# Late sums gathered chunk by chunk: join, norm and application of each chunk ahead of the splits

## The chip, the cores and the metric

The kernel runs on one core of one Trainium2 chip. The metric is the device time in microseconds (us), the median of several executions.

## The reference, cut to what matters

Two transformer layers with layer norms after each part (post-norm). The change lies between the first layer's experts and the second layer's attention.

```python
x = _layernorm(x + _L0_attn_ref(x, ...))
x = _layernorm(x + _L0_ffn_ref(x, ...))    # 14 routed experts (top 2) and 2 shared ones
x = _layernorm(x + _L1_attn_ref(x, ...))   # q, k, v with low-rank additions to q and v, 16 heads of 8
x = _layernorm(x + _L1_ffn_ref(x, ...))    # weights and activations rounded in blocks to 4 bits
```

x has 4 rows of 1,024 tokens with 128 channels. The second line ends as

```python
routed_out = jnp.einsum('end,ne->nd', routed, masked)      # two experts per token, with their gates
return (routed_out + shared).reshape(B, T, D)
def _layernorm(x, axis=-1, eps=1e-05):
    m = jnp.mean(x, axis=axis, keepdims=True)
    v = jnp.var(x, axis=axis, keepdims=True)
    return (x - m) / jnp.sqrt(v + eps)
```

and the third begins with

```python
qkv = (x @ w_qkv + b_qkv).reshape(Bb, Nn, 3, H, HD).transpose(2, 0, 3, 1, 4)
q = q + jnp.einsum('bhnr,rd->bhnd', jnp.einsum('bhnd,dr->bhnr', q, a_q), b_q) * LORA_SCALE   # v alike
```

## The kernel before, in words

The activations stay in SBUF as `act`, 32 tiles of 128 tokens x 128 channels. A chunk is four tiles (512 tokens); there are eight. The experts have worked in two groups of 16 tiles: `GROUP` is 16, `LATE` is 4, the first chunk of the second group. When `stage_heads` (L1568) begins, the first half of `act` is complete and normed. The second half still lacks the routed experts' sums: they lie in memory, two for each token, with gates.

`stage_heads` does two things. It finishes the second half, and it turns every chunk into queries, keys and values of the second layer. Each engine runs its own list of instructions in order; semaphores tie the lists together.

- **GpSimd** issues 32 gathers (`fetch`, L1758), one for each tile and each of the two picks, through a ring of 8 buffers: gather n waits for join n - 8. Then it fills `keys` with -1 (L1773), and then it computes the last of three bf16 terms of chunks 4 to 7 (`last_term`, L1764).
- **VectorE** first folds the low-rank weights (L1827 to L1839). Then for each gather it does a `join` (L1798: act += gate x sum), first all tiles of pick 0, then those of pick 1; between the joins, `split` of chunks 0 to 3 (L1785). After the last join `norm_rest` (L1814) computes mean and deviation of all sixteen tiles and applies them to three tiles of each chunk, ScalarE (L1735) to the fourth.
- **TensorE** transposes a chunk (`turn`, L1669), and projects it (`project`, L1676): queries and keys, then values by tile with their bias.
- **ScalarE** copies the turned chunk out of PSUM (`keep_x`, L1719), then queries, keys and values (`keep_projected`, L1723).
- **split(c)** on VectorE makes three bf16 terms of queries and keys that together hold an f32: a cast of `full` (first term), the rest, a cast of the rest (second term), and for chunks 0 to 3 also the last term.
- **SyncE** stores the six terms of a chunk to memory (`store`, L1652; two transfers). Behind the stores of chunks 0 to 3 it loads the first pair of heads (`load_pair`, L1546, twelve transfers), for which `keys` must be filled, and then stores chunks 4 to 7.

Turns of chunks 4 to 7 wait for the norm (`vector_normed`, `scalar_normed`). `full` and `terms` have two buffers each: chunk c + 2 waits until c's terms are made (`full`) or stored (`terms`, semaphores `terms_out`). The attention stage begins when all engines have reached the end of the block. Its VectorE takes maxima for some 650 us; nothing of it is edited.

Of the kernel before, what the change touches and what calls it, by code (L numbers as in the profile page):

```python
# [1567 lines left out]
def stage_heads(nc, a, act, vals, queries, keys, q_dram, k_dram, terms_out, pair_in):  # L1568


    queries, keys = queries[:, :, 0, :], keys[:, :, 0, :]
    FETCHES = PICKS * GROUP
    with ExitStack() as ctx:
# [51 lines left out]
        v_kept = s.sem("v_kept")  # L1625
        high_ready = s.sem("high_ready")
# [8 lines left out]
        OFF_VECTOR = 3  # L1635

        def wait_for_terms(eng, c):
            if c < LATE:
                eng.wait_ge(early_terms, c + 1)
            else:  # L1640
                eng.wait_ge(late_terms, c - LATE + 1)
# [25 lines left out]
        def _(pe):  # L1667
# [37 lines left out]
            for c in range(CHUNKS):  # L1705
                if 2 <= c + 1 < CHUNKS and c + 1 != LATE:
                    turn(c + 1)
                project(c)
                if c + 1 == LATE:
                    turn(LATE)  # L1710

        @block.scalar
        def _(sc):
# [22 lines left out]
            def norm_rest():  # L1736
                sc.wait_ge(var_ready, 1)
                sc.activation(rstd[:, :], rstd[:, :], ACT.Sqrt).then_inc(std_ready, 1)
                sc.wait_ge(shift_ready, 1)
                for c in range(LATE):  # L1740
                    t = TPC * c + OFF_VECTOR
                    sc.activation(act[:, GROUP + t, :], act[:, GROUP + t, :], ACT.Identity, bias=shift[:, t:t + 1],
                                  scale=rstd[:, t:t + 1]).then_inc(scalar_normed, 1)
# [4 lines left out]
            for c in range(CHUNKS):  # L1748
                keep_projected(c)
                if c == LATE - 1:  # L1750
                    norm_rest()
                    keep_x(LATE)
                if 2 <= c + 2 < CHUNKS and c + 2 != LATE:
                    keep_x(c + 2)

        @block.gpsimd
        def _(pool):
            def fetch(n):  # L1758
                wait_count(pool, joined, n - FETCH_RING + 1)
                pool.indirect_dma_start(fetched[:, n % FETCH_RING, :], None, a["late_sums"],  # L1760
                                        bass.IndirectOffsetOnAxis(slot_row[:, n:n + 1], 0)
# [11 lines left out]
            pool.memset(keys[:, :, :], -1.0).then_inc(keys_set, 1)  # L1773
            for c in range(LATE, CHUNKS):
# [6 lines left out]
        def _(dve):  # L1781
            chain = Chain(dve, dve_step)

            def split(c):
                row, slot = divmod(c, 2)  # L1785
                dve.wait_ge(full_ready, 2 * c + 2)
                wait_count(dve, terms_out[slot], ROW_STORES * row)
                chain(dve.tensor_copy(terms[:, slot, 1:5:3, :], full[:, slot, :, :]))
# [3 lines left out]
                if c < LATE:  # L1792
# [4 lines left out]
            def join(n):  # L1797
                k, t = divmod(n, GROUP)  # L1798
# [973 lines left out]
```

## Time and profile before

| | us |
|---|---|
| median of 3 runs | 1314.85 |
| lowest and highest | 1312.91, 1321.15 |
| the profiled execution | 1316.29 |
| its span | 1314.5 |
| TensorE, VectorE, ScalarE, GpSimd busy | 1084.0, 1070.6, 833.0, 319.5 |
| `stage_heads`, from its first to the next stage's first instruction | 348.57 to 432.30 |

The profile is of one execution. In a timeline row the first number is the start in us from the beginning of the span, the second the length, then engine, line, operation, output <- input with shapes; "x8" means that eight such instructions are merged, and a bracket gives the idle time before and what ended it. PE is TensorE, DVE VectorE, ACT ScalarE, POOL GpSimd, SPq the queue of transfers that SyncE issues.

### The profile page before, as it was taken

To read this page: it belongs to the slowest core of one execution; us is meant where nothing else is said; L and a number is where in the kernel's file an instruction comes from. 1 tells how busy PE (TensorE), PEld (TensorE's weight loads), DVE (VectorE), ACT (ScalarE), POOL (GpSimd) and SP (SyncE) were. 2 spreads that over 40 slices of the span, in tenths; PEclk is the share of its full clock that TensorE was granted. 3 is DMA by queue.
4 is the path that set the end of the run, shared out by engine and by line. 5 is a ranking of instruction groups with operands and counts; after the bars stand their busy time and mean duration, and the time that the engine had idled before them with its cause. 6 is when DMAs were issued, how large, how long until landed. Compare 5 with 4: busy or idle time off the path is not lost. (4 is left out here: it accounts for less than half of the span.)

```text
span 1314.5 us, 23844 instructions
## 1 busy us (share of the span) xinstructions
PE 1084.0 (82%) x7186; PEld 457.6 (35%) x7186; DVE 1070.6 (81%) x1488; ACT 833.0 (63%) x1638; POOL 319.5 (24%) x327
## 2 busy tenths in 40 slices
PE   6864678988667499999999999999999988846884
PEld 1344546777444022222222222222222211434664
DVE  3798798856665789999898998989989979277987
ACT  2315657866423078888788887878878878343443
POOL 3864586426273300000000000000000000013430
PEclk9985789988688589999899998999989988567997
DMA  8500013435233200101001000010100220100002
GB/s 297 159 1 18 22 39 92 136 103 137 67 121 102 65 18 26 32 26 28 24 25 29 25 28 24 26 29 24 30 22 28 68 65 9 36 2 0 1 0 65
DMA packets 79982, 67.38 MB, mean 51 GB/s; under 512 B 12272, under 2 KB 66576, under 8 KB 79888
## 3 DMA queue, kind: packets, MB, share of 16 engines
q1 hardware_dynamic: 75216, 57.68, 15.1%
q0 software_dynamic: 4096, 8.40, 2.2%
q8 instruction: 41, 0.67, 0.2%
q14 instruction: 53, 0.43, 0.1%
q10 hardware_dynamic: 576, 0.20, 0.1%
HBM read 37.10 MB, written 28.87 MB: 50 GB/s over the span
## 5 line engine op out<-in xcount | busy, mean ns | idle before, releaser
L2183 DVE TENSOR_REDUCE at_peak<-at_score_ps 128x2 f32<-128x1024 f32 x512 | 603.4, 1221 | 58.9 <-PE at_score_ps L2033 54.3
L2124 ACT ACTIVATE at_weights<-at_key_ps 128x512 f32<-128x512 f32 x1024 | 532.4, 602 | 124.6 <-PE at_key_ps L2056 114.2
L2056 PE MATMUL at_key_ps<-queries,keys 50*128 50x512 bf16 x1024 | 319.3, 396 | 34.7 <-ACT at_weights L2124 26.5
L2069 PE MATMUL at_out_ps<-at_weights,at_values 128*32 128x512 f32 x2048 | 287.8, 635 | 0.7 <-ACT at_weights L2124 0.7
L2033 PE MATMUL at_score_ps<-keys,queries 48*128 48x512 bf16 x1024 | 265.7, 402 | 19.5 <-DVE at_peak L2183 12.6
L2056 PEld LDWEIGHTS at_key_ps<-queries,keys 50*128 50x128 bf16 x1024 | 78.0, 95 | 383.8 <-ACT at_weights L2124 346.5
L1999 POOL TENSOR_TENSOR at_level<-at_top,at_unit 128x16 bf16<-128x16 f32 x32 | 7.1, 222 | 391.6 <-DVE at_top L2174 391.6
L2033 PEld LDWEIGHTS at_score_ps<-keys,queries 48*128 48x128 bf16 x1024 | 57.5, 95 | 100.2 <-DVE at_peak L2183 83.6
L1022 POOL DMA_INDIRECT expert_rows<-ex_h_pack,ex_slot_row x64 | 75.1, 1173 | 30.9 <-issue 18.9
L1990 POOL COPY at_values<-vals 128x128 f32 (+1 forms) x32 | 9.3, 291 | 235.2 <-PE at_out_ps L2069 235.2
L2069 PEld LDWEIGHTS at_out_ps<-at_weights,at_values 128*32 128x32 f32 x2048 | 41.0, 110 | 62.7 <-issue 56.4
L1228 ACT ACTIVATE ex_hidden<-ex_up_ps,ex_tile_scale 128x256 f32<-128x256 f32 x92 | 38.6, 470 | 36.0 <-PE ex_up_ps L1139 35.8
L1137 PE MATMUL ex_up_ps<-ex_rows_ch,ex_w_half 128*128 128x128 f16 x184 | 42.9, 239 | 17.3 <-issue 11.3
L1343 DVE COPY ex_rows_ch<-ex_rank_ps 128x512 f16<-128x512 f16 x46 | 19.4, 421 | 32.7 <-PE ex_rank_ps L1106 31.5
L1152 PE MATMUL ex_down_ps<-ex_w_half,ex_hidden_hi 128*128 x184 | 43.3, 239 | 2.9 <-DVE ex_hidden_lo L1318 1.8
L1318 DVE SCALAR_TENSOR_TENSOR ex_hidden_lo<-ex_hidden,ex_tile_scale,ex_hidden_hi 128x256 f16<-128x256 f32 x92 | 40.4, 480 | 5.8 <-ACT ex_hidden_hi L1242 5.7
L203 PE MATMUL ra_qkv_ps<-ra_x_ch,ra_w_qkv 128*128 128x512 f32 x48 | 33.4, 784 | 12.8 <-ACT ra_q L278 4.4
L1153 PE MATMUL ex_down_ps<-ex_w_half,ex_hidden_hi 128*128 x184 | 43.5, 239 | 0.1
L1033 POOL DMA_INDIRECT ex_fetched<-expert_sums,ex_slot_row x32 | 31.3, 977 | 50.3 <-DMA expert_sums<-ex_sums 36.7
L1139 PE MATMUL ex_up_ps<-ex_rows_ch,ex_w_half 128*128 128x128 f16 x184 | 42.9, 239 | 0.0
L1242 ACT ACTIVATE ex_hidden_hi<-ex_hidden,ex_tile_scale 128x256 f16<-128x256 f32 x92 | 41.7, 500 | 1.5
L1154 PE MATMUL ex_down_ps<-ex_w_half,ex_hidden_lo 128*128 x184 | 42.4, 233 | 0.0
(341 smaller groups left out, 1718.1 us busy)
## 6 DMA issues: line engine op xcount, KB each, us to landing
keys<-k_terms SPq DMA_DIRECT2D x192, 32.0 KB
queries<-q_terms SPq DMA_DIRECT2D x192, 32.0 KB
expert_rows<-moe_blank SPq DMA_DIRECT2D x2, 2944.0 KB, 16.3
expert_sums<-ex_sums SPq DMA_DIRECT2D x46, 128.0 KB
ex_rows<-expert_rows SPq DMA_DIRECT2D x22, 256.0 KB
heads_out<-at_out_sb SPq DMA_DIRECT2D x128, 32.0 KB, 1.6
q_terms<-hd_terms SPq DMA_DIRECT2D x8, 384.0 KB, 3.0
k_terms<-hd_terms SPq DMA_DIRECT2D x8, 384.0 KB, 3.5
```

Of the source, the lines that this page charges most:

```text
L1022: pool.indirect_dma_start(rows_dram[g], at_slots(g, k, t), h_pack[:, GROUP * g + t, :, :].rearrange("p h c -> p (h c)"), None).then_inc(ro ...
L1137: pe.matmul(out, weights_of(e, 0, k), rows_ch[:, n % 3, j, 0, :], start=True, stop=False)
L1139: mm = pe.matmul(out, weights_of(e, 1, k), rows_ch[:, n % 3, j, 0, :], start=False, stop=True)
L1152: pe.matmul(out, hidden_hi[:, u % 4, k, cols], weights_of(e, 2, k), start=first, stop=False)
L1153: pe.matmul(out, hidden_hi[:, u % 4, k, cols], weights_of(e, 3, k), start=False, stop=False)
L1154: mm = pe.matmul(out, hidden_lo[:, u % 4, k, cols], weights_of(e, 2, k), start=False, stop=last)
L1242: last = sc.activation(by_tile(hidden_hi[:, u % 4, :, :], j), by_tile(hidden[:, u % 4, :, :], j), ACT.Copy, scale=d.scale[:, g, 1, 2 * i + ...
L2033: mm = pe.matmul(score_ps[half][:, hh, :], queries[at:at + STACK, slot, qt * P:(qt + 1) * P], keys[at:at + STACK, slot, half * CHUNK:(half ...
L2056: pe.matmul(key_ps[at % BANKS][:, :], keys[lines, slot, kt * P:(kt + 1) * P], queries[lines, slot, half * CHUNK:(half + 1) * CHUNK], start ...
L2069: mm = pe.matmul(out_ps[at:at + VCOLS, :], values[:, slot % 2, kt, hh, :], weights[:, kt % 2, hh, half * CHUNK:(half + 1) * CHUNK], start= ...
L2124: sc.activation(weights[:, kt % 2, hh, half * CHUNK:(half + 1) * CHUNK], key_ps[at % BANKS][:, :], ACT.Exp).then_inc(tile_used, 1)
L2183: dve.tensor_reduce(peak[:, slot, half, :, qt:qt + 1], score_ps[half][:, :, :], AX.X, ALU.max).then_inc(peak_done, 1)
```

## The change

The gathers' order becomes chunk by chunk: both picks of chunk 4's tiles, then of chunk 5's, and so on (`late_tile`). VectorE handles a late chunk in one go (`arrive`: eight joins, norm, application to two tiles, ScalarE to the other two), and the order of its list is arrive 0, split 0, arrive 1, splits 1 and 2, arrive 2, splits 3 and 4, arrive 3, splits 5 to 7. The first cast of each split moves to ScalarE (`keep_high`), ahead of ScalarE's norm work. VectorE fills `keys` as its first instruction. TensorE turns each chunk one ahead except the last. The last term of chunk 7 moves from GpSimd to VectorE.

```diff
         LOADS = 7
-        OFF_VECTOR = 3
+        OFF_VECTOR = 2
+        PER_CHUNK = PICKS * TPC
+        NORM_BEHIND = (0, 1, 3, 5)
+        def late_tile(n):
+            c, rest = divmod(n, PER_CHUNK)
+            k, t = divmod(rest, TPC)
+            return k, TPC * c + t
         def wait_for_terms(eng, c):
-            if c < LATE:
-                eng.wait_ge(early_terms, c + 1)
+            if c < LATE or c == CHUNKS - 1:
+                eng.wait_ge(early_terms, min(c, LATE) + 1)
             else:
                 eng.wait_ge(late_terms, c - LATE + 1)
...
             pe.wait_ge(cleared, 1)
             pe.wait_ge(w_ready, 1)
             for c in range(CHUNKS):
-                if 2 <= c + 1 < CHUNKS and c + 1 != LATE:
+                if 2 <= c + 1 < CHUNKS - 1:
                     turn(c + 1)
                 project(c)
-                if c + 1 == LATE:
-                    turn(LATE)
+                if c + 1 == CHUNKS - 1:
+                    turn(c + 1)
         @block.scalar
         def _(sc):
...
                 sc.activation(vals[:, slot * TPC:(slot + 1) * TPC, 8 * row:8 * (row + 1), :]
                               .rearrange("p k q d -> p k (q d)"), v_ps[slot][:, :, :], ACT.Copy).then_inc(v_kept, 1)
-            def norm_rest():
-                sc.wait_ge(var_ready, 1)
-                sc.activation(rstd[:, :], rstd[:, :], ACT.Sqrt).then_inc(std_ready, 1)
-                sc.wait_ge(shift_ready, 1)
-                for c in range(LATE):
-                    t = TPC * c + OFF_VECTOR
-                    sc.activation(act[:, GROUP + t, :], act[:, GROUP + t, :], ACT.Identity, bias=shift[:, t:t + 1],
-                                  scale=rstd[:, t:t + 1]).then_inc(scalar_normed, 1)
+            def keep_high(c):
+                sc.wait_ge(full_ready, 2 * c + 2)
+                wait_count(sc, terms_out[c % 2], ROW_STORES * (c // 2))
+                sc.activation(terms[:, c % 2, 1:5:3, :], full[:, c % 2, :, :], ACT.Copy).then_inc(top_ready, 1)
+            def norm_chunk(c):
+                sc.wait_ge(var_ready, c + 1)
+                at = slice(TPC * c, TPC * (c + 1))
+                sc.activation(rstd[:, at], rstd[:, at], ACT.Sqrt).then_inc(std_ready, 1)
+                sc.wait_ge(shift_ready, c + 1)
+                for t in range(TPC * c + OFF_VECTOR, TPC * (c + 1)):
+                    last = sc.activation(act[:, GROUP + t, :], act[:, GROUP + t, :], ACT.Identity,
+                                         bias=shift[:, t:t + 1], scale=rstd[:, t:t + 1])
+                last.then_inc(scalar_normed, 1)
             keep_x(0)
             keep_x(1)
             sc.wait_ge(w_ready, 1)
             for c in range(CHUNKS):
                 keep_projected(c)
-                if c == LATE - 1:
-                    norm_rest()
-                    keep_x(LATE)
-                if 2 <= c + 2 < CHUNKS and c + 2 != LATE:
+                keep_high(c)
+                if c in NORM_BEHIND:
+                    norm_chunk(NORM_BEHIND.index(c))
+                if 2 <= c + 2 < CHUNKS:
                     keep_x(c + 2)
         @block.gpsimd
         def _(pool):
             def fetch(n):
                 wait_count(pool, joined, n - FETCH_RING + 1)
+                k, t = late_tile(n)
+                at = k * GROUP + t
                 pool.indirect_dma_start(fetched[:, n % FETCH_RING, :], None, a["late_sums"],
-                                        bass.IndirectOffsetOnAxis(slot_row[:, n:n + 1], 0)
+                                        bass.IndirectOffsetOnAxis(slot_row[:, at:at + 1], 0)
                                         ).then_inc(fetch_in[n % FETCH_RING // 2], 16)
             def last_term(c):
...
             pool.wait_ge(slots_in, 16)
             for n in range(FETCHES):
                 fetch(n)
-            pool.memset(keys[:, :, :], -1.0).then_inc(keys_set, 1)
-            for c in range(LATE, CHUNKS):
+            for c in range(LATE, CHUNKS - 1):
                 last_term(c)
             for finished in a["finished"]:
...
             def split(c):
                 row, slot = divmod(c, 2)
-                dve.wait_ge(full_ready, 2 * c + 2)
-                wait_count(dve, terms_out[slot], ROW_STORES * row)
-                chain(dve.tensor_copy(terms[:, slot, 1:5:3, :], full[:, slot, :, :]))
+                dve.wait_ge(top_ready, c + 1)
                 chain(dve.tensor_tensor(rest[:, slot, :, :], full[:, slot, :, :], terms[:, slot, 1:5:3, :],
                                         ALU.subtract))
                 dve.tensor_copy(terms[:, slot, 0:6:5, :], rest[:, slot, :, :]).then_inc(high_ready, 1)
-                if c < LATE:
+                if c < LATE or c == CHUNKS - 1:
                     dve.wait_ge(high_ready, c + 1)
                     dve.tensor_tensor(terms[:, slot, 2:4, :], rest[:, slot, :, :], terms[:, slot, 0:6:5, :],
                                       ALU.subtract).then_inc(early_terms, 1)
             def join(n):
-                k, t = divmod(n, GROUP)
+                k, t = late_tile(n)
                 dve.wait_ge(fetch_in[n % FETCH_RING // 2], 32 * (n // FETCH_RING + 1))
                 if k > 0:
-                    dve.wait_ge(joined, n - GROUP + 1)
+                    dve.wait_ge(joined, n - TPC + 1)
                 dve.scalar_tensor_tensor(out=act[:, GROUP + t, :], in0=fetched[:, n % FETCH_RING, :],
-                                         scalar=gate[:, n:n + 1], in1=act[:, GROUP + t, :],
+                                         scalar=gate[:, k * GROUP + t:k * GROUP + t + 1], in1=act[:, GROUP + t, :],
                                          op0=ALU.mult, op1=ALU.add).then_inc(joined, 1)
-                if n > GROUP:
-                    statistics(t - 1)
-            def statistics(t):
-                dve.wait_ge(joined, GROUP + t + 1)
-                dve.bn_stats(stats[:, t, :], act[:, GROUP + t, :]).then_inc(chain.sem, 1)
-                chain.k += 1
-            def norm_rest():
+            def norm_chunk(c):
+                at = slice(TPC * c, TPC * (c + 1))
+                for t in range(TPC):
+                    dve.wait_ge(joined, PER_CHUNK * c + TPC + t + 1)
+                    dve.bn_stats(stats[:, TPC * c + t, :], act[:, GROUP + TPC * c + t, :]).then_inc(chain.sem, 1)
+                    chain.k += 1
                 dve.wait_ge(chain.sem, chain.base + chain.k)
-                layer_norm_scale(dve, chain, stats, mean[:, :], rstd[:, :], tmp[:, :])
+                layer_norm_scale(dve, chain, stats[:, at, :], mean[:, at], rstd[:, at], tmp[:, at])
                 dve.engine_nop().then_inc(var_ready, 1)
-                dve.wait_ge(std_ready, 1)
-                chain(dve.reciprocal(rstd[:, :], rstd[:, :]))
-                dve.scalar_tensor_tensor(out=shift[:, :], in0=mean[:, :], scalar=-1.0, in1=rstd[:, :], op0=ALU.mult,
+            def apply_norm(c):
+                at = slice(TPC * c, TPC * (c + 1))
+                dve.wait_ge(std_ready, c + 1)
+                chain(dve.reciprocal(rstd[:, at], rstd[:, at]))
+                dve.scalar_tensor_tensor(out=shift[:, at], in0=mean[:, at], scalar=-1.0, in1=rstd[:, at], op0=ALU.mult,
                                          op1=ALU.mult).then_inc(shift_ready, 1)
-                for c in range(LATE):
-                    for t in range(TPC * c, TPC * c + OFF_VECTOR):
-                        last = dve.tensor_scalar(act[:, GROUP + t, :], act[:, GROUP + t, :], mean[:, t:t + 1],
-                                                 rstd[:, t:t + 1], ALU.subtract, ALU.mult)
-                    last.then_inc(vector_normed, 1)
+                for t in range(TPC * c, TPC * c + OFF_VECTOR):
+                    last = dve.tensor_scalar(act[:, GROUP + t, :], act[:, GROUP + t, :], mean[:, t:t + 1],
+                                             rstd[:, t:t + 1], ALU.subtract, ALU.mult)
+                last.then_inc(vector_normed, 1)
+            dve.memset(keys[:, :, :], -1.0).then_inc(keys_set, 1)
             dve.wait_ge(loaded, 16 * LOADS)
             dve.wait_ge(ident_in, 16)
             dve.wait_ge(lora_done, 1)
...
             chain(dve.tensor_scalar(b_q[:, :], v_ps[0][:, 0, 0:1], SCALE, None, ALU.mult))
             dve.tensor_copy(b_v[:, :], v_ps[1][0:1, 0, :]).then_inc(w_ready, 1)
             dve.wait_ge(gates_in, 16)
-            FIRST_JOINS, JOINS_BETWEEN = 8, 5
-            done = 0
-            for c in range(LATE):
-                upto = FIRST_JOINS + JOINS_BETWEEN * c
-                for n in range(done, upto):
+            def arrive(c):
+                for n in range(PER_CHUNK * c, PER_CHUNK * (c + 1)):
                     join(n)
-                done = upto
-                split(c)
-            for n in range(done, FETCHES):
-                join(n)
-            statistics(GROUP - 1)
-            norm_rest()
-            for c in range(LATE, CHUNKS):
+                norm_chunk(c)
+                apply_norm(c)
+            arrive(0)
+            split(0)
+            arrive(1)
+            split(1)
+            split(2)
+            arrive(2)
+            split(3)
+            split(4)
+            arrive(3)
+            for c in range(LATE + 1, CHUNKS):
                 split(c)
```

## Rows read from the trace of the kernel before

**Rows 1.** Timeline of TensorE: start us, length us, operation, [idle before <-releaser]
```profile
402.20 1.97 PE L1674 MATMUL hd_turn_ps<-hd_ident,act 128*128 128x128 f32 x8 [19.00 <-DVE act L1823]
...
404.00 2.08 PE L1681 MATMUL hd_qk_ps<-hd_x_ch,hd_w_q 128*128 128x512 f32 x2
...
410.30 0.66 PE L1674 MATMUL hd_turn_ps<-hd_ident,act 128*128 128x128 f32 x4
...
415.74 0.66 PE L1674 MATMUL hd_turn_ps<-hd_ident,act 128*128 128x128 f32 x4
```

**Rows 2.** Timeline of SyncE's queue (SPq): issues of transfers
```profile
399.50 0.86 SPq L1553 DMA_DIRECT2D keys<-k_terms  x1
...
407.58 0.67 SPq L1558 DMA_DIRECT2D queries<-q_terms  x1
...
432.30 0.34 SPq L1950 DMA_DIRECT2D identity<-ident  x1
```

**Rows 3.** Timeline of GpSimd (POOL), 350 to 430 us: gathers, fill, last term
```profile
350.75 0.95 POOL L1760 DMA_INDIRECT hd_fetched<-expert_sums,hd_slot_row  x1 [1.98 <-DMA hd_slot_row<-late_slots]
...
359.50 1.64 POOL L1760 DMA_INDIRECT hd_fetched<-expert_sums,hd_slot_row  x1 [0.30 <-issue]
...
366.96 1.66 POOL L1760 DMA_INDIRECT hd_fetched<-expert_sums,hd_slot_row  x1 [0.30 <-issue]
...
394.99 0.94 POOL L1760 DMA_INDIRECT hd_fetched<-expert_sums,hd_slot_row  x1 [0.30 <-DVE act L1802]
...
395.94 3.53 POOL L1773 MEMSET keys<- 128x4096 bf16 x1
...
427.25 2.12 POOL L1766 TENSOR_TENSOR hd_terms<-hd_rest,hd_terms 128x1024 bf16<-128x1024 f32 x1 [2.92 <-DVE hd_terms L1791]
```

**Rows 4.** Timeline of VectorE (DVE), 354 to 402 us
```profile
354.31 0.61 DVE L1831 SCALAR_TENSOR_TENSOR hd_mix<-hd_qk_ps,hd_mask 128x128 f32<-128x128 f32 x2 [6.00 <-PE hd_qk_ps L1696]
...
358.68 1.64 DVE L1802 SCALAR_TENSOR_TENSOR act<-hd_fetched,hd_gate,act 128x128 f32<-128x128 f32 x6
...
362.70 0.61 DVE L1802 SCALAR_TENSOR_TENSOR act<-hd_fetched,hd_gate,act 128x128 f32<-128x128 f32 x2 [2.37 <-DMA hd_fetched<-expert_sums,hd_slot_row]
...
365.85 0.69 DVE L1791 CAST hd_terms<-hd_rest 128x1024 bf16<-128x1024 f32 x1
...
366.58 1.23 DVE L1794 TENSOR_TENSOR hd_terms<-hd_rest,hd_terms 128x1024 bf16<-128x1024 f32 x1
...
399.03 0.19 DVE L84 TENSOR_TENSOR hd_mean<-hd_stats 128x16 f32<-128x16 f32 x1
...
400.91 0.25 DVE L1818 RECIPROCAL hd_rstd<-hd_rstd 128x16 f32<-128x16 f32 x1 [0.34 <-ACT hd_rstd L1738]
...
401.29 3.17 DVE L1823 TENSOR_SCALAR act<-act,hd_mean,hd_rstd 128x128 f32<-128x128 f32 x12
```

**Rows 5.** Feed-forward: timelines of GpSimd and VectorE; line 668, ns min/median/max
```profile
1281.56 2.59 POOL L2378 TENSOR_TENSOR ff_inner<-ff_inner,ff_h_inverse 128x1408 f32<-128x1408 f32 x1 [1.06 <-DVE ff_h_inverse L2686]
...
1282.17 3.45 DVE L668 SCALAR_TENSOR_TENSOR ff_inner<-ff_h_square,ff_inner 128x1408 f32<-128x1408 bf16 x1
...
L668 DVE SCALAR_TENSOR_TENSOR ff_inner<-ff_h_square,ff_inner x8: 1600/1772/3453, 1202.2 to 1289.7; 128x1408 f32<-128x1408 bf16 x8
```

**Rows 6.** Groups of VectorE by line, shapes apart: a fill
```profile
L1380 DVE MEMSET ex_all_ones<- 128x128 bf16 x1 | 0.2, 165 | 0.0
```

**Rows 7.** Groups of ScalarE (ACT): xcount | busy us, mean ns | idle before
```profile
L1728 ACT ACTIVATE hd_full<-hd_qk_ps,hd_b_q 128x512 f32<-128x512 f32 x8 | 5.5, 687 | 19.8 <-PE hd_qk_ps L1682 19.8
...
L1742 ACT ACTIVATE act<-act,hd_shift,hd_rstd 128x128 f32<-128x128 f32 x4 | 1.6, 483 | 0.5 <-DVE hd_shift L1819 0.5
...
L1237 ACT ACTIVATE ex_hidden_hi<-ex_hidden,moe_scales 128x1024 f16<-128x1024 f32 x16 | 18.4, 1148 | 0.5
```

**Rows 8.** Timeline of ScalarE (ACT): the values of chunk 0
```profile
365.63 0.60 ACT L1733 ACTIVATE vals<-hd_v_ps 128x512 f32<-128x512 f32 x1 [1.80 <-PE hd_v_ps L1688]
```

**Rows 9.** Transfers by line: xcount, KB each, us to landing
```profile
k_terms<-hd_terms SPq DMA_DIRECT2D x8, 384.0 KB, 3.5
```

More of the change, by code:

```diff
@@ L1625, in stage_heads @@
         v_kept = s.sem("v_kept")
+        top_ready = s.sem("top_ready")
         high_ready = s.sem("high_ready")
```

## Prediction

> **What bounds the kernel now.** I read the page first: span 1314.5 us, VectorE 81% busy, but the chain that ended last lies in the feed-forward, so the averages say nothing of this change. I then asked for the timeline of each engine in the stage that the diff edits, 348 to 432 us. TensorE shows the hole: after chunk 3 it stands still for 19.00 us until VectorE has normed the second half, and turns chunk 4 at 402.20 [rows 1]. From there four chunks follow, and the next stage begins at 432.30 [rows 2]. The hole is there because one norm covers sixteen tiles, and the norm needs all 32 gathers: GpSimd starts them from 350.75 to 394.99, 1.43 us apart [rows 3]; the norm's first small operation is at 399.03 [rows 4]. So the stage is: gathers, one norm, four chunks. Per chunk, TensorE needs 6.3 us from the first product at 404.00 to the next turn at 410.30, and 5.44 from turn to turn after that [rows 1].
>
> Two gathers have to be read closely. One without disturbance takes 0.94; the one at 366.96 took 1.66, and ended 0.81 after the end of VectorE's subtraction at 366.58 [rows 3, 4]. The one at 359.50 took 1.64, and ended 0.82 after the end of the run of six joins at 358.68 [rows 3, 4]. Both VectorE operations have two SBUF inputs. A gather that starts under one waits for its end. The feed-forward shows the same between VectorE and a GpSimd tensor operation: GpSimd holds 1281.56 to 1284.15, and a VectorE operation that takes 1.60 at its shortest takes 3.45 [rows 5].
>
> The sum is made on the profiled execution, 1316.29 us (span 1314.5); the median of the runs is 1314.85, 1.4 lower, and the predicted time is the median less the gain.
>
> **Parts that cost nothing.** The fill of `keys` leaves GpSimd (3.53 [rows 3]) and comes first on VectorE. A VectorE fill of 128 elements took 165 ns [rows 6], so 4,096 cost at most 32 x 0.165 = 5.3 and, by GpSimd's row, perhaps 3.5; VectorE is idle 6.00 us up to 354.31 [rows 4], which hides both. If not hidden, the excess delays the weights by as much. SP's twelve pair loads no longer wait for this fill: they started at 399.50 [rows 2] and will now follow directly upon store 3. Two applications a tile on ScalarE instead of one (0.48 each [rows 7]) lie beside VectorE's.
>
> **Prices used.** Joins run 0.27 apart (six in 1.64), so eight cost 2.2. A norm of one chunk: four statistics, 0.9 (an estimate, at the 0.22 apart of the small ones); first small operation to reciprocal 1.88 (399.03 to 400.91), which depends little on the width; 0.38 to the first application, 0.6 for two: 3.8 in all [rows 4]. It is paid four times now, and ScalarE must be free for the square root in the middle. A split without its first cast costs 1.23 + 0.69, and 1.23 more for the last term on VectorE [rows 4]. That cast moves to ScalarE: 128x1024 to bf16. No row has it; the nearest, 128x1024 to f16 on ScalarE, took 1.148 [rows 7]. Below it I see no less than the 0.69 of VectorE, above no more than the 2.12 that GpSimd took for a tensor of this size [rows 3]. I take 1.15, since engine and shape agree. The cast waits for a store to land (that of two chunks before), and behind it on ScalarE stand the square root, the applications and the next x, so VectorE and TensorE wait with it. Per chunk ScalarE then has 1.27 for queries and keys, 0.6 for values, 1.15 and 0.6 for the next x [rows 7, 8].
>
> **The walk.** Times are on the clock of the trace of before.
> - Chunk 4's eight joins end at 363.3, where eight joins ended before [rows 4]. The norm's small ones end at 365.7, but ScalarE is busy with chunk 0's values until 366.2 [rows 8] and with the cast until 367.3, so the application ends at 368.5 (VectorE) and 368.9 (ScalarE). Split 0, which ended at 367.8 [rows 4], is now 368.5 to 371.8.
> - Chunk 5's joins wait for gather 15. It starts under the subtractions of split 0 and ends at 372.6; its rows are there near 374.6. Applied at 378.9. Splits 1 and 2 follow, the second waiting for ScalarE's cast until 383.0: done at 386.2.
> - A gather may not run more than eight ahead of the joins, so gather 24 waits for the first of chunk 6's joins, at 386.5, and starts under a run of joins. Chunk 6 is applied at 392.0; split 3 ends at 395.3, split 4, after ScalarE's cast at 396.1, at 398.1.
> - Gathers 26 to 31 start beside applications, splits 3 and 4 and joins. Holding each that starts under such an operation to its end plus 0.8, gather 31 starts at 400.3 (before 394.99 [rows 3]) and ends at 401.65. Behind it on GpSimd's queue stands chunk 4's last term, 2.12 long, to 404.1.
> - Chunk 7's last rows land near 403.4. Their joins have two SBUF inputs and wait for that last term: done at 404.8. With statistics, norm and applications chunk 7 is ready at 408.95, 17 us after chunk 6, where before everything was ready near 402.2.
> - Only chunk 7 then remains: turn and copy to 410.3, product 4.94 to 6.3 to 415.3 or 416.6 [rows 1], values 0.6, cast 1.15, split 3.2: 421.2 to 422.0, with short waits on ScalarE in between. The cast of chunk 7 also needs store 5 landed (3.5 after issue [rows 9]): near 416.8, which is no later than the values.
> - SP: stores 0 to 3, then twelve pair loads (399.50 to 407.58 and one issue: 8.75 us [rows 2]), now 396.5 to 405.3, then store 4, landed at 409.5. Chunk 6's cast on ScalarE waits for that landing; it comes up at 412.1, so this costs nothing, with 2.6 to spare. With faster gathers it would be late next.
> - Tail: GpSimd's last term started at 427.25 and took 2.12, to 429.37; the next stage began 2.93 later [rows 2, 3]. The same behind 421.2 or 422.0 gives 424.1 to 424.9, against 432.30. Gain 8.2 or 7.4; I take 8.
>
> The attention and all behind it have the same instructions and start from the same state (pair 0 loaded, others not), so I carry the 8 us through unchanged: 1316.3 - 8 = 1308.3 for the profiled execution, 1314.85 - 8 = **1306.9** for the median.
>
> **A rule weighed against the rows.** The Trainium skill, SBUF — State Buffer, section Who interferes with whom, says that a VectorE `tensor_tensor` takes only the read side of the port pair that it shares with GpSimd, and infers that making DMA descriptors needs the write side; by that no gather would wait for a subtraction or a join. The two gathers above speak against it [rows 3, 4]: they ended 0.8 after such an operation, at 0.7 over the usual length. By the rule the time would be that of the first rival.
>
> **Rivals.**
> - *The gathers keep the pace of before.* Then gather 31 starts near 395 as it did [rows 3], chunk 7's joins follow split 4 at once and end at 400.2, and it is ready at 404.35 instead of 408.95. It doesn't all arrive: store 4, behind the pair loads, lands at 409.5 and holds chunk 6's cast on ScalarE; chunk 7's split then starts under chunk 6's last term on GpSimd and waits 1.2. End of the stage 421.05, gain 11.2: **1303.6**. For it: most gathers of before took 0.94 and casts, the other ones that can hold them, are fewer on VectorE. Against it: the two rows above, and joins that now run eight in a row.
> - *Slower: every gather is held.* If VectorE, denser now, holds each gather as long as the two rows (1.65 + 0.30 between), 31 of them take 60.5: gather 31 starts at 411.2, 10.9 later than in the walk, and the stage ends 10.9 later, at 435.0 to 435.8: 3.1 us more than before, **1318.0**. It decides where the 8 us of the walk are gone, from a mean distance of about 1.86 us on; before, it was 1.43. Against it: VectorE waits for ScalarE several times, and gathers pass then.
> - *ScalarE's cast is dear.* At 2.12 instead of 1.15 it is on the path about five times (the first norm, splits 2 and 4, chunks 6 and 7): 5 us lost, gain 3: **1311.9**. For it: the strided bf16 output, which no row shows.
> - *The hole is only moved:* that the norm of chunk 7 waits as long as the common norm did, because VectorE works through splits 1 to 4 first. The walk has that already, at 6.7 us (408.95 against 402.2); the three chunks done before it are what is left of the gain.
>
> **How the numbers follow.** The walk 0.62, gathers at the old pace 0.20, dear cast 0.10, all gathers held 0.08. A measurement of this kernel tells about 1% (13 us) from no change. The walk's own range is 1304.0 to 1309.5: product at either length, one or two gathers held more or less, at 1 us each. The 8 in 10 range takes in the first rival below and the dear cast above: 1302.0 to 1311.9. A gain over 13.1 us needs the old gather pace and none of the waits behind it; I give 0.14, for what the walk may have counted twice. A loss over 1% needs more than every gather held: 0.04. Within 1%: 0.82.
>
> **What would show it.** TensorE's hole of 19.0 split into smaller ones and chunks 4 to 6 projected before 406; gather 31 starting near 400 rather than 395, with stretched gathers (1.6) beside subtractions and joins; chunk 7's turn near 409; ScalarE's new cast at 1.1 to 1.2; VectorE's last joins beside GpSimd's first last term, one of them longer than 0.35; the next stage beginning near 424. I am wrong if gather 31 starts near 395, if store 4 rather than the norm of chunk 7 sets chunk 6's cast, if the cast takes 2 us, or if the attention does not begin as much earlier as it ends.

## The result

| us | before | after |
|---|---|---|
| median (4 runs each) | 1316.0 | 1297.76 |
| lowest and highest | 1312.91, 1321.15 | 1292.93, 1308.95 |
| the profiled execution, its span | 1316.29, 1314.5 | 1299.55, 1297.7 |
| `stage_heads`, first to next stage's first instruction | 83.7 | 349.76 to 423.33: 73.6 |

The ratio is 0.9875 (0.9838 to 0.9911): faster by 1.25%, below the range of 1302.0 to 1311.9. Over all executions of the study the means are 1301.2 (14 of after) and 1315.2 (49 of before), 14.0 us apart; single executions of after spread by 16 us and of before by 21, so this mean says more than the first 18.

The hole of 19.00 us [rows 1] is gone. TensorE's timeline of after (start, length, operation, idle before and what ended it; L1685 is `turn`, L1692 the first product of a chunk):

```profile
383.44 0.66 PE L1685 MATMUL hd_turn_ps<-hd_ident,act 128*128 128x128 f32 x4
...
388.88 0.66 PE L1685 MATMUL hd_turn_ps<-hd_ident,act 128*128 128x128 f32 x4
...
394.33 0.64 PE L1685 MATMUL hd_turn_ps<-hd_ident,act 128*128 128x128 f32 x4
...
407.65 1.09 PE L1685 MATMUL hd_turn_ps<-hd_ident,act 128*128 128x128 f32 x4 [1.03 <-DVE act L1839]
409.43 2.07 PE L1692 MATMUL hd_qk_ps<-hd_x_ch,hd_w_q 128*128 128x512 f32 x2 [0.69 <-ACT hd_x_ch L1732]
```

The three turns without a wait are those of chunks 4 to 6, all before 395; before, chunk 4's was at 402.20 [rows 1]. Only chunk 7 waits for its norm, 1.03 us. GpSimd's timeline, against [rows 3]:

```profile
382.75 1.65 POOL L1779 DMA_INDIRECT hd_fetched<-expert_sums,hd_slot_row  x1 [0.30 <-issue]
...
385.96 1.23 POOL L1779 DMA_INDIRECT hd_fetched<-expert_sums,hd_slot_row  x1 [0.31 <-issue]
388.87 1.07 POOL L1779 DMA_INDIRECT hd_fetched<-expert_sums,hd_slot_row  x1 [1.67 <-DVE act L1818]
...
396.15 1.65 POOL L1779 DMA_INDIRECT hd_fetched<-expert_sums,hd_slot_row  x1 [0.31 <-issue]
398.11 1.30 POOL L1779 DMA_INDIRECT hd_fetched<-expert_sums,hd_slot_row  x1 [0.30 <-issue]
399.71 0.94 POOL L1779 DMA_INDIRECT hd_fetched<-expert_sums,hd_slot_row  x1 [0.31 <-DVE act L1818]
400.67 2.14 POOL L1785 TENSOR_TENSOR hd_terms<-hd_rest,hd_terms 128x1024 bf16<-128x1024 f32 x1
...
414.36 2.12 POOL L1785 TENSOR_TENSOR hd_terms<-hd_rest,hd_terms 128x1024 bf16<-128x1024 f32 x1 [3.13 <-DVE hd_terms L1807]
```

VectorE's, against [rows 4] (L1805 is the subtraction that makes the rest, L1810 the last term, L1818 the joins):

```profile
350.68 3.47 DVE L1843 MEMSET keys<- 128x4096 bf16 x1 [1.19 <-PEq L829]
...
382.37 1.23 DVE L1810 TENSOR_TENSOR hd_terms<-hd_rest,hd_terms 128x1024 bf16<-128x1024 f32 x1
385.13 1.23 DVE L1805 TENSOR_TENSOR hd_rest<-hd_full,hd_terms 128x1024 f32<-128x1024 f32 x1 [1.53 <-ACT hd_terms L1750]
...
388.25 2.18 DVE L1818 SCALAR_TENSOR_TENSOR act<-hd_fetched,hd_gate,act 128x128 f32<-128x128 f32 x8
...
395.76 1.22 DVE L1810 TENSOR_TENSOR hd_terms<-hd_rest,hd_terms 128x1024 bf16<-128x1024 f32 x1
397.33 1.23 DVE L1805 TENSOR_TENSOR hd_rest<-hd_full,hd_terms 128x1024 f32<-128x1024 f32 x1 [0.35 <-ACT hd_terms L1750]
...
399.20 4.56 DVE L1818 SCALAR_TENSOR_TENSOR act<-hd_fetched,hd_gate,act 128x128 f32<-128x128 f32 x8
...
406.56 0.60 DVE L1839 TENSOR_SCALAR act<-act,hd_mean,hd_rstd 128x128 f32<-128x128 f32 x2
...
420.23 1.23 DVE L1810 TENSOR_TENSOR hd_terms<-hd_rest,hd_terms 128x1024 bf16<-128x1024 f32 x1
```

The fill of `keys` runs where VectorE had nothing. The last gather starts at 399.71, the last term ends at 421.46. Chunk 7 is normed at 407.56: VectorE's two applications end at 407.16, ScalarE's two (L1758, below) 0.4 later. SyncE's queue and ScalarE's part with the new cast (L1750), each in its own timeline:

```profile
406.42 0.67 SPq L1558 DMA_DIRECT2D queries<-q_terms  x1
407.13 0.59 SPq L1667 DMA_DIRECT2D q_terms<-hd_terms  x1
407.76 0.63 SPq L1667 DMA_DIRECT2D k_terms<-hd_terms  x1
...
423.33 0.34 SPq L1971 DMA_DIRECT2D identity<-ident  x1
```

```profile
406.68 0.88 ACT L1758 ACTIVATE act<-act,hd_shift,hd_rstd 128x128 f32<-128x128 f32 x2 [0.44 <-DVE hd_shift L1836]
...
411.24 1.06 ACT L1750 ACTIVATE hd_terms<-hd_full 128x1024 bf16<-128x1024 f32 x1 [0.22 <-DMA k_terms<-hd_terms]
...
417.16 1.05 ACT L1750 ACTIVATE hd_terms<-hd_full 128x1024 bf16<-128x1024 f32 x1
```

The stage is 10.1 us shorter in these two profiles, the spans are 16.8 apart. The other 7 us lie at the attention's end, in a stretch that the change doesn't touch. The table by stretches of four us there (TensorE's granted clock stands under PEclk) of before, and of after:

```profile
1104.00:1108.00 4.00, 2.85 (x22) 0.69 (x21) 3.97 (x3) 3.96 (x9) 0.00 (x0) 1.00 0.04 10
1108.00:1112.00 4.00, 3.53 (x22) 0.58 (x15) 3.96 (x3) 2.68 (x6) 0.00 (x0) 0.71 0.09 23
1112.00:1116.00 4.00, 3.74 (x15) 0.46 (x15) 3.97 (x3) 2.06 (x4) 0.00 (x0) 0.50 0.00 0
```

```profile
1103.00:1107.00 4.00, 3.49 (x24) 0.88 (x24) 3.96 (x3) 3.51 (x7) 0.00 (x0) 1.00 0.00 0
1107.00:1111.00 4.00, 2.56 (x16) 0.53 (x13) 3.97 (x3) 3.52 (x7) 0.00 (x0) 1.00 0.00 0
1111.00:1115.00 4.00, 3.31 (x22) 0.61 (x21) 0.68 (x1) 2.96 (x7) 0.00 (x0) 1.00 0.00 0
```

In before TensorE, busy 2.85 of 4 us, falls to the lower of its two levels (0.50, 1.2 GHz) and stays there to the attention's end; in after, busy 2.56 to 3.49, it keeps the upper (1.00, 2.4 GHz). From the start of the last maximum to the start of the last exponent it took 36.2 us in before and 28.5 in after. So two questions were open: does an attention that begins earlier always end so (then the change earns 7 us there), or was that chance; and why does the stage itself give 10 and not 8.

### The profile page after: what moved, and what is told of

It reads as the page before. It is cut to its first block and busy times, and to the rows that moved or that the text cites. A ratio compares the mean times of both kernels' runs of the same rounds, so it can differ in the third digit from the quotient of the medians.

```text
span 1297.7 us, 23877 instructions
## 1 busy us (share of the span) xinstructions
PE 1081.5 (83%) x7186; PEld 459.7 (35%) x7186; DVE 1074.1 (83%) x1505; ACT 841.6 (65%) x1653; POOL 312.3 (24%) x325
## 5 line engine op out<-in xcount | busy, mean ns | idle before, releaser
L2077 PE MATMUL at_key_ps<-queries,keys 50*128 50x512 bf16 x1024 | 315.9, 391 | 36.5 <-ACT at_weights L2145 27.9
L2090 PE MATMUL at_out_ps<-at_weights,at_values 128*32 128x512 f32 x2048 | 280.3, 620 | 0.7 <-ACT at_weights L2145 0.7
```

The lines of the kernel that those rows point to most:

```text
L2077: pe.matmul(key_ps[at % BANKS][:, :], keys[lines, slot, kt * P:(kt + 1) * P], queries[lines, slot, half * CHUNK:(half + 1) * CHUNK], start ...
L2090: mm = pe.matmul(out_ps[at:at + VCOLS, :], values[:, slot % 2, kt, hh, :], weights[:, kt % 2, hh, half * CHUNK:(half + 1) * CHUNK], start= ...
```

## The experiments

Theories of the first question: **caused** (the earlier start keeps the clock up) against **chance**. For the second: the walk's steps, one by one.

**e1_again**: the kernel after, unedited, timed again.

> The changed kernel once more. Known: the heads stage ends 9.0 us earlier than before (423.33 against 432.30), and in the one profile of each the attention's last steps ran at the full clock after the change and at half of it before, worth about 7.7 us. Theory 'chance': the clock of the last steps falls or not from run to run, in either kernel. Then the single times lie on two levels some 8 us apart (near 1298 and 1307), and over five rounds the ratio moves up towards 0.992 (9 to 10 us of 1316). Theory 'caused': the change makes the last steps run at the full clock. Then the times keep to one level and the ratio stays near 0.987.

1300.33 (1296.77 to 1308.67, 10 runs), ratio 0.9898 (0.9864 to 0.9932). The single times lie neither on one level nor on two. Its profile kept the upper clock at the end (28.5 us again), yet its span was 1303.3: its `stage_heads` took 77.4. There chunk 7's products ran at the lower level from first to last, 413.28 to 422.55, 9.3 us where after's took 7.2; the stretches of four us of e1:

```profile
414.00:418.00 4.00, 4.00 (x8) 1.84 (x6) 1.92 (x2) 2.72 (x5) 0.12 (x1) 0.50 0.57 197
418.00:422.00 4.00, 4.00 (x12) 2.74 (x12) 0.00 (x0) 0.36 (x1) 2.00 (x1) 0.50 0.19 63
```

The gain shrank from 18 to some 13 us. The mean granted clock of each execution is on record too: 0.883 to 0.905 in the 14 of after, and the three at 0.883 and 0.885 took 1307.1 to 1308.95. So the clock differs between executions of after as well.

**e2_tail_before, e3_tail_after**: in the attention's last eight steps TensorE gets two more score products a step, whose results nobody reads, in the kernel before and after.

```diff
                     tile(1, 2)
                     weigh_values(i, slot, kt, last and slot == SLOTS - 1)
+                    if last and slot == SLOTS - 1:
+                        if kt == 0:
+                            pe.wait_ge(peak_done, PAIRS * UNITS)
+                        for hh in range(2):
+                            at = HEAD_ROWS * hh
+                            pe.matmul(score_ps[0][:, hh, :], queries[at:at + STACK, slot, 0:P], ...)
```

> The kernel before, with two more score products (results unused) in each of the eight last steps of the attention, where TensorE otherwise waits 0.47 us a step for ScalarE. Both theories: if a busier TensorE holds its clock there, the last steps take 2.4 us each in every run, and the kernel gains up to 7.7 us in runs that had lost the clock: about 1308. If the clock falls all the same, each step takes 3.7 plus 0.9, and it is some 7 us slower than before, 1323.

> The changed kernel with the same two products in the last steps. Chance: with the clock's chance gone from both, it stands 9 to 10 us below the kernel before with the same products (about 1298 to 1299), and below the changed kernel's own mean where that loses the clock in some runs. Caused: no gain on the changed kernel itself, which never loses the clock; the distance to the other is the stage's 9 to 10 as well.

Before with it: 1310.09 (10 runs, mean 1311.1), ratio 0.9972 (0.9942 to 1.0002); after with it: 1297.09 (4 runs, mean 1297.2), 0.987 (0.9811 to 0.9929). The end of the attention took 30.1 and 30.0 us in their profiles, both at the upper level throughout: made alike in both, it leaves 13.0 us by medians, 14.0 by means, between the kernels. In these two profiles the stages took 84.4 and 71.4, also 13.0 apart. So the gain doesn't need a different end.

**e4_late**: behind the stage's work GpSimd fills a free buffer eleven times, so that the attention begins later.

```diff
             for finished in a["finished"]:
                 pool.sem_clear(finished)
+            pool.wait_ge(joined, FETCHES)
+            pool.wait_ge(early_terms, LATE + 1)
+            for step in range(11):
+                pool.memset(fetched[:, :, :], 0.0).then_inc(lag, 1)
+                pool.wait_ge(lag, step + 1)
```

> The changed kernel with eleven fills in a row on GpSimd (about 10.5 us, a buffer no longer needed) behind its last work in the heads stage, so that the attention begins about 9 us later, near 432, as before. Chance: the time is that of before (1316 plus or minus 4, runs on two levels). Caused by the order of work in the stage: the attention's end stays fast and 7 to 8 us of the gain remain, 1308. Caused by the earlier start: as with chance, 1316 in every run.

1315.28, ratio 1.0003 (0.9969 to 1.0037). GpSimd's timeline of this run:

```profile
418.14 11.04 POOL L1801 MEMSET hd_fetched<- 128x1024 f32 x11 [5.00 <-DVE hd_terms L1816]
432.30 0.11 POOL L2031 MEMSET at_unit<- 128x16 f32 x1 [3.11 <-POOLq L1574]
```

VectorE's work ended at 418.0; with after's 1.87 from there the next stage would have begun at 419.9, so it was 12.4 late (more than I had meant). The whole is 13.8 later than e1 (0.0105 of 1315). What the stage gives is carried through the attention about one for one. Its profile had the low clock at the end (36.2 us), the two earlier ones of after had not. e2 and e3 put all of the gain into the stage, so *caused* is not needed, and the profile of e5 (below, a kernel like after) speaks against it: its attention began at 421.84, sooner than after's, and yet TensorE fell to the lower level and the end took 40.0 us. The stretches of e5:

```profile
1086.00:1090.00 4.00, 2.78 (x19) 0.76 (x22) 3.93 (x4) 3.66 (x8) 0.44 (x2) 1.00 0.00 0
1090.00:1094.00 4.00, 3.53 (x20) 0.42 (x15) 3.97 (x3) 2.65 (x6) 0.00 (x0) 0.75 0.02 6
1094.00:1098.00 4.00, 3.74 (x16) 0.43 (x12) 3.97 (x3) 2.06 (x4) 0.00 (x0) 0.50 0.00 0
```

The rest cuts the kernel behind the stage: the attention, the projection and the feed-forward are left out, so that 14 us are 3% of the time.

```diff
-                stage_attention(nc, a, act, vals, mixed, queries, keys, ...)
+                    @block.sync
+                    def _(sp):
+                        sp.dma_start(out.rearrange("(t p) c -> p t c", p=P), act[:, :, :]).then_inc(stored, 16)
+                        ...
+                return
```

**c1_cut_before, c2_cut_after**:

> The kernel before, ended behind the heads stage: the attention, the projection and the feed-forward are left out, and the output is the normed activations as they then stand. About 445 us (the next stage began at 432.3, then a store of 2 MB). It is the reference for the three kernels beside it: what the change does to the stage alone, with none of the attention's chances.

> The changed kernel ended at the same place. If the stage's gain is what the two first profiles show (83.7 to 73.5 us), it is 10 us below the cut kernel before. If all of the 13 us of the full kernels comes from the stage, 13 us. In the prediction it was 8.

446.67 (443.66 to 448.02) and 432.67 (432.38 to 434.33): 14.0 by medians, 13.2 by means (446.25, 433.01). As far as four runs each can tell, all of the whole kernel's gain is in the stage. In their profiles the stages took 87.4 and 72.2. In c1 it was 3.7 longer than in before's profile. By stretches, c1:

```profile
406.00:412.00 6.00, 6.00 (x22) 3.61 (x22) 2.28 (x4) 1.89 (x4) 0.00 (x0) 0.86 0.14 41
412.00:418.00 6.00, 6.00 (x29) 4.08 (x30) 3.14 (x5) 3.02 (x6) 2.12 (x1) 0.99 0.29 100
418.00:424.00 6.00, 6.00 (x18) 3.10 (x17) 1.61 (x3) 1.86 (x4) 2.12 (x1) 0.72 0.47 163
424.00:430.00 6.00, 6.00 (x18) 3.18 (x17) 1.97 (x4) 1.86 (x3) 2.12 (x1) 0.72 0.21 73
```

TensorE never stood still from 406 to 430, and twice fell to the lower level for a part: its 29 instructions in six us become 18. Before's profile had the full clock in these chunks (5.44 from turn to turn [rows 1]). The kernel before has four late chunks in a row on TensorE's path, so what the clock takes from them should show at the end; after has one, whose products took 2.1 longer in e1 than in after's profile (9.3, 7.2). That after loses less by this is argued from these rows, not tried.

**c3_term_back**: c2 with chunk 7's last term on GpSimd again. **c5_term_only**: c1 with that term alone moved to VectorE.

```diff
# c3, against after
-                if c < LATE or c == CHUNKS - 1:
+                if c < LATE:
-            for c in range(LATE, CHUNKS - 1):
+            for c in range(LATE, CHUNKS):
                 last_term(c)
```

> The changed kernel, cut, with chunk 7's last term given back to GpSimd (one part of the change undone). The prediction took the end of the stage as 2.93 us behind the last term on either engine: then it costs only 2.12 against 1.23, 0.9 us. The trace after the change shows 1.88 us from VectorE's last term to the next stage, and GpSimd has 14 semaphores to clear behind its own last term: then it costs 0.9 + 1.05 = 2 us.

> The kernel before, cut behind the heads stage, with one part of the change alone: chunk 7's last term on VectorE. If the stage's end waits for GpSimd's 14 semaphore clears behind its last term (2.93 us to the next stage after GpSimd's last term, 1.88 after VectorE's) and for 2.12 instead of 1.23, it is 1.9 us below the cut kernel before (446.7): 444.7. If the prediction's tail holds (2.93 behind either), 0.9 below.

c3: 433.67 (433.0 to 434.7), 1.0 more than c2. c5: 443.64 (442.57 to 445.57), 3.0 less than c1. The last work and the next instruction of SyncE, in c3 (GpSimd's timeline, then SyncE's queue):

```profile
417.23 2.12 POOL L1785 TENSOR_TENSOR hd_terms<-hd_rest,hd_terms 128x1024 bf16<-128x1024 f32 x1 [3.78 <-DVE hd_terms L1807]
```

```profile
422.27 0.40 SPq L2771 DMA_DIRECT2D out<-act  x1
```

and in c5 (VectorE's, then SyncE's):

```profile
427.71 1.23 DVE L1794 TENSOR_TENSOR hd_terms<-hd_rest,hd_terms 128x1024 bf16<-128x1024 f32 x1
```

```profile
430.80 0.40 SPq L2750 DMA_DIRECT2D out<-act  x1
```

Behind GpSimd's term 2.92 us pass (422.27 less 419.35), behind VectorE's 1.86 (430.80 less 428.94); in c1 and c2 2.92 and 1.85. With 0.89 for the term itself the move is worth 1.95 by these rows. The times around it, 1.0 and 3.0, are medians of four runs that spread by 2 to 4. Also, c5 to c7 were timed later than c1 to c4 (the kernel before, beside them, had means of 1316.8 and 1313.4), so a difference across the two sets is less sure than one within a set. What GpSimd has behind its term, and no longer on the path, are its `sem_clear`s; that they are the 1.06 was not tried by themselves.

**c4_cast_back**: c2 with the first cast of each split on VectorE, as before.

```diff
-                keep_high(c)
...
-                dve.wait_ge(top_ready, c + 1)
+                dve.wait_ge(full_ready, 2 * c + 2)
+                wait_count(dve, terms_out[slot], ROW_STORES * row)
+                chain(dve.tensor_copy(terms[:, slot, 1:5:3, :], full[:, slot, :, :]))
```

> The changed kernel, cut, with the first cast of each split back on VectorE (0.71 us each there, 1.05 on ScalarE). If ScalarE is what the stage waits for (its cast is ahead of the square root and of the next x), it is up to 3 us faster; if VectorE's list is (five casts of 0.71 ahead of chunk 7's norm, and gathers held by them), 3 to 5 us slower.

435.67 (434.3 to 437.24): 3.0 more. The cast on ScalarE takes 1.05 for VectorE's 0.69 and still wins, since VectorE's list sets when chunk 7 is normed: 2.2 us later after the stage's start in c4's profile than in c2's.

**c6_fill_back**: c2 with the fill of `keys` on GpSimd behind the gathers, as before.

```diff
+            pool.memset(keys[:, :, :], -1.0).then_inc(keys_set, 1)
             for c in range(LATE, CHUNKS - 1):
                 last_term(c)
...
-            dve.memset(keys[:, :, :], -1.0).then_inc(keys_set, 1)
```

> The changed kernel, cut, with the fill of the keys given back to GpSimd, behind the gathers (3.53 us). It delays chunk 4's last term by 3.5 us and the pair loads until about 5 us later, and with them store 4. If, as in the prediction, chunk 6's cast waits for chunk 7's norm and not for store 4 (2.6 us to spare), it costs 1 to 3 us on the changed kernel's 432.7. If the store of chunk 4 is already the later of the two, as the trace after the change suggests (the cast waited 0.22 us for it), it costs 4 to 5.

437.01 (435.1 to 437.78): 4.3 more. SyncE's queue and ScalarE's cast of chunk 6 in it:

```profile
401.84 0.81 SPq L1553 DMA_DIRECT2D keys<-k_terms  x1
...
411.00 0.62 SPq L1667 DMA_DIRECT2D k_terms<-hd_terms  x1
```

```profile
414.52 1.06 ACT L1750 ACTIVATE hd_terms<-hd_full 128x1024 bf16<-128x1024 f32 x1 [4.31 <-DMA k_terms<-hd_terms]
```

The pair loads wait for the fill until 401.84, store 4 waits behind them, is issued at 411.00 and has landed at 414.5, and the cast waits 4.31 for it. Up to chunk 7's norm c6 is as early as c2 (57.0 after the stage's start, on VectorE); its whole stage took 75.4 where c2's took 72.2, so 3.1 of the 4.3 are seen in the profiles, all behind the norm. In after the same cast waited 0.22. Store 4 stands right at the path's edge.

**c7_better, e5_better**: the two waits that after's profile still shows for GpSimd and VectorE (1.67 in the list above, and 4.72 of VectorE for ScalarE's square root in the first norm) are taken away: a ring of 16 buffers for the gathers, and ScalarE's copy of the values behind the norm. c7 is cut, e5 is the whole kernel.

```diff
+LATE_RING = 16
...
-                wait_count(pool, joined, n - FETCH_RING + 1)
+                wait_count(pool, joined, n - LATE_RING + 1)
...
                 if c in NORM_BEHIND:
                     norm_chunk(NORM_BEHIND.index(c))
+                keep_values(c)
```

> The changed kernel, cut, with a ring of 16 gathers in place of 8 (in the traces gather 16 waits 0 to 3.7 us and gather 24 1.7 us for joins), and with ScalarE's copy of the values behind the norm's square root in place of ahead of it (VectorE waited 2.3 to 4.7 us there for chunk 4's). If gathers and chunk 4's norm are what the last chunk waits for: 2 to 4 us below 432.7. If VectorE's list of splits is, or store 4 behind the pair loads: within 1 us.

> The same in the whole kernel. With the stage's gain as in the cut kernel it is 2 to 4 us below the changed kernel's 1300.5 (14 runs), ratio to before 0.987; if the stage gains nothing by it, 0.990 as there.

c7: 433.38 (431.38 to 437.27), e5: 1302.75 (6 runs), ratio 0.988 (0.9839 to 0.9922): no gain shows in the times. The stage itself was a little shorter in both profiles, 70.1 in c7 and 70.9 in e5, where c2 had 72.2 and the shortest of after's 71.4. But c7's stage began 2.0 later than c2's, and e5 lost 11.5 at the attention's end against after (40.0, 28.5). Whether the two waits are worth 2 us stays open. GpSimd's and VectorE's timelines of c7 say why it isn't more:

```profile
397.46 1.66 POOL L1786 DMA_INDIRECT hd_fetched<-expert_sums,hd_slot_row  x1 [0.30 <-issue]
400.86 2.16 POOL L1792 TENSOR_TENSOR hd_terms<-hd_rest,hd_terms 128x1024 bf16<-128x1024 f32 x1 [1.74 <-DVE hd_terms L1814]
```

```profile
400.69 4.05 DVE L1825 SCALAR_TENSOR_TENSOR act<-hd_fetched,hd_gate,act 128x128 f32<-128x128 f32 x8
```

The gathers are done at 399.12, 3 us sooner after the stage's start than in c2, but VectorE comes to chunk 7's joins only at 400.69, behind split 4, and there GpSimd's term holds them: 4.05 for eight joins that take 2.18 elsewhere.

## Why the prediction was wrong, step by step

The mechanism was right: the hole went, chunks 4 to 6 left the path, chunk 7's norm sets the end, the fill and the second application cost nothing, the cast on ScalarE takes 1.05 (1.15 taken), and the stage's gain arrives whole. The size was off by 6 us, and with it the chance of 0.82 for "within 1%". The terms that failed are the tail behind the last work (2.93 taken, 1.87 measured), the gathers held by runs of joins (last gather 51.7 after the stage's start in the walk, 48.1 to 50.0 in five profiles) and the stage before, taken from one profile (83.7).

- **The base, 83.7 us.** The sum was made on one profile in which all the late chunks but the first had TensorE's full clock. Three profiles of it (before, e2, c1) give 83.7, 84.4 and 87.4, a mean of 85.2: some 1.4 us that the sum left out. c5's, 82.4 with its last term moved, fits them: 84.4 with the 1.95 added back. Only c1's shows later chunks at the lower level. The change's worth was priced as positions on one trace; what the clock may take from the chunks that leave the path has no term.
- **The end of the stage, 75.5 to 76.3 us after its start.** Five profiles of after's (after, e1, e3, c2, and e4 without its lag, 72.2) give 71.4 to 77.4, a mean of 73.3: 2.6 earlier. Three terms make it, read in after's profile (73.6). Chunk 7 was normed 57.8 after the start, the walk had 60.4: 2.6 gained. The chunk itself took longer than the walk's 12.3 to 13.0, 13.9 (407.56 to 421.46), with its first products at TensorE's lower level (2.07, not 1.02; granted clock 0.50, in the row below): 0.9 to 1.6 lost. The tail was 1.87 instead of 2.93: 1.06 gained. That tail was the plain slip: I moved the last work from GpSimd to VectorE and carried the time behind GpSimd's along. The stretch of after in which chunk 7's products run:

```profile
408.00:412.00 4.00, 3.31 (x7) 1.51 (x6) 0.98 (x2) 3.00 (x5) 2.13 (x1) 0.50 0.58 200
```

- **Why chunk 7 was early: the late runs of joins hold no gather.** The walk held each gather under a subtraction or a run of joins. Subtractions do hold them: the four stretched gathers in the list above end 0.80 to 0.85 after the subtraction they started under (384.40 and 383.60, 387.19 and 386.36, 397.80 and 396.98, 399.41 and 398.56). The later runs of joins don't: the gather at 388.87, under a run of eight, took 1.07. So the last gather started 50.0 after the stage's start instead of 51.7 and wasn't held itself (0.94), and chunk 7's joins ended 54.0 after it, not 56.2: 2.2 of the 2.6. The gather of before that I read as held by joins, 1.64 at 359.50 [rows 3], stood under the first run, of six, and was not alone: under that run the eighth gather is held in 13 of the 14 profiles, 1.62 to 1.94 long and done 0.8 after the run, and only in after's profile not (1.11). In c2, GpSimd's and VectorE's timelines:

```profile
361.28 1.62 POOL L1779 DMA_INDIRECT hd_fetched<-expert_sums,hd_slot_row  x1 [0.30 <-issue]
```

```profile
360.43 1.64 DVE L1818 SCALAR_TENSOR_TENSOR act<-hd_fetched,hd_gate,act 128x128 f32<-128x128 f32 x6
```

So the row was read rightly, and carrying it over to the runs of chunks 5 to 7 was wrong. What tells the first run from the later ones is open.

- **The rule weighed against the rows.** By what the Trainium skill, SBUF — State Buffer, section Who interferes with whom, infers (making DMA descriptors needs the write side, and a `tensor_tensor` takes only the read side), no gather would wait for a `tensor_tensor`. The four rows above, 0.80 to 0.85 behind their subtractions, speak against it for subtractions of 1,024 columns, as the prediction had it.
- **Store 4, "2.6 to spare".** By the prediction's own sign (store 4 sets chunk 6's cast) this was a miss in after, where the cast waited 0.22 for it, and in e3 (0.19); in e1, e4 and c2 it didn't wait. Counted from the stage's start, the cast of after came up 2.3 us sooner than in the walk, and the store landed 0.5 later. The 0.22 cost nothing there (ScalarE stood idle for 0.95 behind that cast); c6 shows that a store some 4 us later is paid for. With faster gathers it is late next, as the prediction said: in c7 the cast waited 1.03 for it.
- **The joins of chunk 7 behind GpSimd's first last term** was right (4.56 in after, 4.05 in c7). The measured time lies nearer to the first rival's 1303.6 than to the walk's 1306.9, but not by that rival's account alone: its last gather stands 46.4 after the stage's start (near 395), the measured ones 48.1 to 50.0.
- **The attention carried through unchanged** holds in the mean (e4), not between two profiles: its end alone differed by 7.7 us.

85.2 less 73.3 is 11.9, of 14.0 measured. The other 2 stay open: each profile of the stage is one execution, and they spread by 3 to 6 us. Open too is why TensorE's clock falls at the attention's end in some executions (before, e4, e5) and not in others (after, e1); an earlier start doesn't decide it (e5).

## What to carry to other kernels

Make the sum for a stage on more than one execution where its path runs over one engine without a gap: what may slow that engine belongs to the price of every step that the change takes off it. When the last work of a stage moves to another engine, count again what stands behind it on either. And cut the kernel behind the stage that is edited: 14 us in 447 were plain with four runs, when in 1315 two sets of four runs gave 18.

## What the runs showed of the hardware that was not expected

- The same code at the attention's end took 28.5, 36.2 or 40.0 us: in before's, e4's and e5's profiles TensorE, busy 2.8 to 2.9 of the 4 us before, fell to the lower level and stayed there to the attention's end; in after's and e1's, busy 2.6 to 3.5 of every 4 us, it didn't.
- Two more products a step made that end 30.0 us at the upper level in both kernels: the kernel before became 0.3% faster by doing more work (0.9972, 0.9942 to 1.0002, so not beyond doubt).
- A gather on GpSimd that starts under a VectorE subtraction with two SBUF inputs ends 0.80 to 0.85 us after it (six cases in after, of 1.23 to 1.78 us). Under the later runs of joins of 128 columns gathers took 1.0 to 1.1 instead of 0.94; under the first run of six, the one gather was held in 13 of 14 profiles.
